# Maxima turned into another PSUM bank, first logits ahead of a norm's transposes, in a hybrid block

## The edit

In the trips the maxima are turned into `ffn_side` instead of `att_side`, which drops TensorE's wait for the residual of b+2 (`s_x1`). The transposes of `h1` of b+2, which go to the same bank, move behind the first group of transposed logits and wait for the copy of the maxima (`s_ms`). VectorE does the third unit-half of the second FFN (`hidden`, k = 2) ahead of `normalise(1, b + 2)` instead of behind it. GpSimd waits for that norm before it starts the low half of the second FFN's first unit. At the beginning VectorE makes the low half of the first norm ahead of the whole quantisation of the gate weights, and eight filler matmuls stand where twelve stood.

```diff
 # GpSimd, trip
                 if rec:
                     norm_rstd(1, b + 2)
+
+                    pool.wait_ge(s_h[1], b * TT + 3 * TT)
                 hidden_low(1, b - 1, 0)
 # ScalarE
-            def max_turned(q):
+            def max_turned(q, src=att_side):
                 act.wait_ge(s_mt, q + 1)
-                a.copy(nmax_t[:, :], att_side[0:3 * H, 0:P].bitcast(BF16)).then_inc(s_ms, 1)
+                a.copy(nmax_t[:, :], src[0:3 * H, 0:P].bitcast(BF16)).then_inc(s_ms, 1)
...
                 tanh(1, b - 1, 1)
-                max_turned(b)
+                max_turned(b, ffn_side)
                 biased(b + 1, 0)
 # VectorE, beginning
-            quantise(1, (0,))
             low(1, 0)
-            quantise(1, (1, 2, 3))
+            quantise(1, (0, 1, 2, 3))
 # VectorE, trip
-                hidden(1, b - 1, (1,))
+                hidden(1, b - 1, (1, 2))
                 if rec:
                     normalise(1, b + 2, x1)
-                hidden(1, b - 1, (2, 3))
+                hidden(1, b - 1, (3,))
 # TensorE, beginning
             total(1)
-            stay_busy(12)
+            stay_busy(8)
             transpose_norm(1, 0)
 # TensorE, trip (turn_max takes its output bank as an argument)
                 project(b + 1, 0)
-                if rec:
-                    pe.wait_ge(s_x1, b + 3)
-                turn_max(b)
+
+                turn_max(b, ffn_side)
                 project(b + 1, 1)
                 up_gate(1, b - 1, (4,))
-                if rec:
-                    pe.wait_ge(s_hi[2], b + 2)
-                    transpose_norm(1, b + 2)
                 pe.wait_ge(s_qkb, b * 2 + 4)
                 logits_t(b, 0, odd)
+                if rec:
+                    pe.wait_ge(s_ms, b + 1)
+                    transpose_norm(1, b + 2)
                 up_gate(1, b - 1, (5,))
```

More of the change, by code:

```diff
@@ L1288, in scores, with turn_max @@
                 ins.then_inc(s_s, 1)
-            def turn_max(q):
+            def turn_max(q, out=att_side):
                 pe.wait_ge(s_mp, q * 4 + 4)
@@ L1293, in turn_max @@
                 for t in range(TT):
-                    ins = t_.transpose(att_side[0:3 * H, t * P // 2:(t + 1) * P // 2].bitcast(BF16),
+                    ins = t_.transpose(out[0:3 * H, t * P // 2:(t + 1) * P // 2].bitcast(BF16),
                                        nmax_p[:, t].rearrange("p a h -> p (a h)"), ident_b[:, :])
```

## The computation

```python
x = x + recurrence(layernorm(x))           # complex diagonal states, scan over time, skip by D
x = x + ffn(layernorm(x), W_up, W_gate, W_down)
x = x + attention(layernorm(x))            # logits, causal mask, softmax over keys, Wo
x = x + ffn(layernorm(x), W_up, W_gate, W_down)

def ffn(x, W_up, W_gate, W_down):          # each w: clip(round(w / s), -1, 1) * s, s = mean|w|
    return (silu(x @ wu.T) * (x @ wg.T)) @ wd.T
```

## Where the time went without the edit

| what | value |
|---|---|
| device time, median of 3 runs | 410.29 us (410.24 to 411.95) |
| the profiled execution: its own time / its span | 410.13 us / 408.4 us |
| TensorE matmul (PE) busy | 377.5 us, 92% |
| VectorE (DVE) busy | 352.1 us, 86% |
| ScalarE (ACT) busy | 175.8 us, 43% |
| GpSimd (POOL) busy | 197.4 us, 48% |
| chain that ended last | DVE 38%, PE 33%, issue 11%, POOL 8% |

### One profiled run, no edit

One profiled execution on the slowest core, in us unless ns is written; L12 is line 12 of the kernel. 1 busy time (PEld: TensorE's weight loads), 2 busy tenths in 40 slices (PEclk: granted clock), 3 DMA queues, 4 the chain that ended last, 5 costly groups with the idle time before them and its releaser, 6 DMA issues.

```text
span 408.4 us, 8750 instructions
## 1 busy us (share of the span) xinstructions
PE 377.5 (92%) x3205; PEld 286.0 (70%) x3205; DVE 352.1 (86%) x691; ACT 175.8 (43%) x290; POOL 197.4 (48%) x256
## 2 busy tenths in 40 slices
PE   6988988789999999999999999999999999988987
PEld 2455666556876888678876888688866877565575
DVE  7889798878999999899989998999988875987755
ACT  3873241281339141843257134814174326603523
POOL 5226345175436761677328642675257432821623
PEclk9999999999999999999999999999999999999999
DMA  6900193076007610391009300660029001820000
GB/s 189 344 9 0 30 127 50 10 98 83 2 2 91 68 53 2 51 108 51 0 2 124 55 26 2 83 71 27 2 44 115 28 2 37 107 42 2 2 28 26
DMA packets 22732, 22.39 MB, mean 55 GB/s; under 512 B 2603, under 2 KB 22187, under 8 KB 22699
## 3 DMA queue, kind: packets, MB, share of 16 engines
q1 hardware_dynamic: 22702, 21.99, 33.1%
HBM read 7.08 MB, written 2.10 MB: 22 GB/s over the span
## 4 chain that ended last, share of the span: by engine, by line
DVE 38%; PE 33%; issue 11%; POOL 8%; ACT 4%; DMA 3%; SPq 1%; DVEq 1%; POOLq 0%; ACTq 0%
PE ffn_ps L1226 8%; PE ffn_side L1239 6%; DVE h L746 5%; DVE nmax L864 5%; DVE nmax L867 4%; DVE up L794 4%; POOL pexp L435 3%; PE att_side L1343 3%; PE att_side L1330 3%; PE att_ps L1258 3%; DVE hid L799 2%; PE att_ps L1251 2%; DVE stats L735 2%; DMA k_even<-parts 2%; ACT pexp L580 2%
## 5 line engine op out<-in xcount | busy, mean ns | idle before, releaser
L417 POOL TENSOR_TENSOR hid_lo<-hid,hid_hi 128x512 f16<-128x512 f32 x63 | 74.4, 1184 | 73.0 <-ACT hid_hi L553 58.5
L548 ACT ACTIVATE th<-ffn_ps,k_tanh 128x512 f32<-128x512 f32 x64 | 44.5, 695 | 81.8 <-PE ffn_ps L1226 59.1
L435 POOL TENSOR_SCALAR_AFFINE_SELECT pexp<-pexp 128x512 f32<-128x512 f32 x64 | 54.0, 870 | 23.2 <-ACT pexp L580 23.1
L794 DVE SCALAR_TENSOR_TENSOR up<-th,ffn_ps 128x512 f32<-128x512 f32 x64 | 43.4, 678 | 12.2 <-ACT th L548 12.0
L580 ACT ACTIVATE pexp<-att_ps 128x1024 f32<-128x1024 f32 x64 | 48.9, 827 | 4.2 <-PE att_ps L1307 4.2
L553 ACT CAST hid_hi<-hid 128x512 f16<-128x512 f32 x60 | 37.6, 627 | 28.8 <-PE ffn_side L1239 14.3
L799 DVE SCALAR_TENSOR_TENSOR hid<-up,ffn_ps 128x512 f32<-128x512 f32 x64 | 43.8, 684 | 4.0 <-PE ffn_ps L1226 0.4
L1239 PE MATMUL ffn_side<-wd_q,hid_hi 128*128 128x256 f16 x192 | 43.5, 273 | 1.9 <-DVE wd_q L983 1.5
L392 POOL TENSOR_SCALAR vs<-mv 128x2 f32<-128x2 f32 x32 | 6.5, 203 | 78.0 <-DVE mv L740 51.1
L1239 PE MATMUL ffn_side<-wd_q,hid_lo 128*128 128x256 f16 x192 | 43.4, 272 | 0.0
L864 DVE TENSOR_REDUCE nmax<-att_ps 128x4 f32<-128x1024 f32 x30 | 36.6, 1220 | 1.7 <-PE att_ps L1275 1.6
(11 more groups left out here) (222 smaller groups left out, 888.5 us busy)
## 6 DMA issues: line engine op xcount, KB each, us to landing
w_f<-parts SPq DMA_DIRECT2D x48, 128.0 KB, 4.8
q_even<-parts SPq DMA_DIRECT2D x24, 128.0 KB, 4.4
k_even<-parts SPq DMA_DIRECT2D x24, 128.0 KB, 5.8
xin<-in_x SPq DMA_DIRECT2D x8, 256.0 KB, 2.8
out<-x SPq DMA_DIRECT2D x7, 256.0 KB, 2.2
w_f<-in_w_up SPq DMA_DIRECT2D x1, 1024.0 KB, 8.1
w_f<-in_w_gate SPq DMA_DIRECT2D x1, 1024.0 KB, 10.2
w_f<-in_w_down SPq DMA_DIRECT2D x1, 1024.0 KB, 12.7
```

The source lines that it names most:

```text
L417: g.tensor_tensor(hid_lo[:, 2 * u:2 * u + 2], hid[:, u % 2], hid_hi[:, 2 * u:2 * u + 2], ALU.subtract).then_inc(s_hlo[f], 1)
L435: g.affine_select(out=blocks, in_=blocks, compare_op=ALU.is_ge, fill=0.0, base=0, pattern=[[0, HG], [1, P]], channel_multiplier=-1).then_i ...
L548: a.activation(th[:, u % 2], ffn_ps[2 * u % 3][:, :], ACT.Tanh, scale=k_tanh[:, 0:1]).then_inc(s_th[f], 1)
L794: v.scalar_tensor_tensor(up1[:, u % 2], th[:, u % 2], 1.0, ffn_ps[k % 3][:, :], ALU.add, ALU.mult).then_inc(s_up1[f], 1)
```

## Measured

Slower: a run takes 0.71% more time than it did.

The changed kernel takes 412.76 us (median of 14 runs) against 410.31 us (median of 14 runs of the kernel before, timed beside it). By these medians it is slower by 2.45 us, or 0.60%. The ratio of the runs is 1.0071 with a 95% interval of 1.0043 to 1.0098. The profiled execution took 412.15 us, the shortest of the fourteen, and its span is 410.4 us, 2.0 us longer than before.

The account below looks back on a forecast made before the run. It took trips to be bound by the start of b's first exponentials on ScalarE; five trips at +0.4 us (+2.0) and +0.2 at the beginning gave +2.2 us, less a little for slack: 412.0 us, range 409.4 to 413.2.

Parts of the forecast that it names:

- main path: In five trips, logits, transposes and ScalarE's copy run ahead of b's first exponentials: about 0.4 us lost each, +2.0 us.
- discount: A little taken off the +2.2 us sum for slack further on, giving 412.0 us.
- The start of the first exponentials sets the trip, and the copy ahead of it takes the gain: On ScalarE, b's first exponentials bound the trip; the transposed norm's copy still precedes them, at 213.16 less about 0.1, against 212.62.
- The norm ends about 0.65 us earlier: VectorE's norm of b+2: filling 0.50 us idle and holding GpSimd back should end it near 210.95.
- The logits start near 211.1, held by the biased keys, and the earlier maxima are off this path: TensorE's logits wait for biased keys ending at 211.03, not the norm, starting near 211.1 instead of 211.94; earlier maxima don't matter.
- Logits 0.67, transposes 0.76 and copy 0.59 us in a row: 0.4 us lost a trip: TensorE's logits and transposes, then ScalarE's copy, end at 213.16 less about 0.1, against 212.62; five trips give +2.0 us.
- The beginning costs 0.2 us: Before the gate weights are done, the copy ends at 23.60 while VectorE was free at 23.43: +0.2 us.
- I take off a little for slack further on: A reduction of unstated size from the +2.2 us sum before the predicted 412.0 us.
- The sum: Five trips' +2.0 us and the beginning's +0.2 us: +2.2 us in all, before the slack.
- The rival, 407.0 us, if the order hardly mattered: The norm's 0.65 us comes through in all five trips: 407.0 us; faster by over 0.5% had chance 0.15.

## Looking back

### Why the prediction was right in its main path and wrong in its discount

The main cause of the 2.45 us: the transposes of the next sequence's norm were put behind the first logits on TensorE, while ScalarE still has to copy them before it may start the exponentials. With the transposes put back ahead of the logits, and everything else of the change kept, the kernel took 406.96 us instead of 412.76; with the new order as the only change it took 413.61 us instead of 410.5. With ScalarE's copy moved behind the first exponentials instead, the changed kernel took 409.44 us.

Times within a trip are read below from the third of the five trips that prepare a norm, and those of the changed kernels are shifted so that the trip's fourth group of maxima starts at 204.41 us as in the kernel before.

- *The start of the first exponentials sets the trip, and the copy ahead of it takes the gain.* This was right. The first exponentials of the five trips that prepare a norm start 0.52, 0.91, 1.26, 1.73 and 2.02 us later than before, and the span is 2.0 us longer.
- *The norm ends about 0.65 us earlier.* It did so by 0.84 us within the trip. The whole difference is its duration, 0.73 us instead of 1.58, once GpSimd waits for it; the idle time of 0.50 us ahead of it, filled by a step of the second FFN, let that step be done early, but the norm started no sooner.
- *The logits start near 211.1, held by the biased keys, and the earlier maxima are off this path.* They started at 211.18, but what came last in that trip were the rows of maxima, which a DMA carries into the query stack: it landed 2.69 us after its issue, 0.14 us behind the keys. So the earlier maxima were on the path, and the time came out right by luck: the new bank let the DMA be issued 0.29 us earlier, and with the old bank and the new order the logits started at 211.46.
- *Logits 0.67, transposes 0.76 and copy 0.59 us in a row: 0.4 us lost a trip.* From the start of the logits to the exponentials the row took 1.79 us, where the sum had 1.96. The exponentials started 0.35 us later within the trip, and a trip became 0.38 us longer.
- *The beginning costs 0.2 us.* VectorE's first step on the units of the first FFN came 0.23 us later, at 27 us, and 0.15 of that was left at 85 us; with the old beginning the changed kernel took 412.52 us, which can't be told from 412.76.
- *"I take off a little for slack further on."* This is the step that failed. The sum stood at +2.2 us, 412.5, and the prediction went down by 0.5 us to 412.0 and held a change within 0.5% the likeliest. There was no slack of that size: beyond the 0.15 us from the beginning, the five trips lost 0.37, 0.39, 0.35, 0.47 and 0.29 us, and all of it reached the end. The profiled executions differ by 2.0 us, 0.2 less than the sum because its terms were a little large, and the medians by 2.45 us, 0.60%. No row had shown slack; ScalarE ran almost without a gap behind the exponentials, which spoke against it. The 0.4 us between the spans and the medians comes from which executions were profiled: the one of the changed kernel lies 0.61 us below its median, the one of the kernel before 0.18 below. Why executions of one kernel differ isn't explained.
- *The rival, 407.0 us, if the order hardly mattered.* The order matters: it costs 3.1 us as the only change (413.61 against 410.5) and 5.8 us beside the rest of the change (412.76 against 406.96). But the gain that the rival named was real: with the old order it came through, at 406.96 us. How it divides among GpSimd's wait, VectorE's order and the other bank wasn't tried. As an estimate from the starts of the logits (211.46 with the old bank and 211.18 with the new), some 0.3 of the 0.8 us that a trip gains there is the bank's.

The change thus joined a gain of 3.5 us with an order that costs more than it. The rest of the change brings its 3.5 us while the transposes stay in front, where they fill the time in which TensorE waits for the rows of maxima anyway; behind the logits it brings 0.85 us (412.76 against 413.61).

### What to carry to other kernels

When work is pulled forward on one engine, look at the fixed order of the engine that consumes it: a consumer that must first take something else now produced later gains nothing and can lose. Put short work that another engine needs into a wait that exists anyway, and not behind what ends that wait. When the sum by rows comes out on one side, take slack off only where a row shows an idle time that would absorb it.

### What the runs showed of the hardware

Holding GpSimd back moved a slowdown more than it removed it. Beside GpSimd's 128x512 subtraction the norm's pair took 1.58 us instead of 0.73; in the kernel after the subtraction meets VectorE's 128x1024 cast instead, which took 1.37 us in the third trip that prepares a norm against 0.69 in the same trip of the kernel before, and 1.163 us on the mean of seven against 0.688. That cast ended at 213.57, 0.55 us after GpSimd's end at 213.02. The Trainium skill, page "SBUF — State Buffer", section "Who interferes with whom", says of the pair of ports that both engines share: "only the shared port pair causes contention, and it's an exclusive lock." The trace agrees: most of the cast's 0.69 us comes after GpSimd's end, as if it had been held until then, and a neighbouring VectorE step on PSUM (the hidden product at 211.60) kept its 0.68 us. What counts is therefore which VectorE instruction meets GpSimd's: the norm was on the chain of waits, the cast is not on it in that trip.

The DMA of 24 KB from SBUF to SBUF took 2.69 us from issue to landing, and in the changed trip the logits waited for it. The Trainium skill, page "DMA: Bandwidth & Descriptors", section "Anatomy of one DMA — SWDGE (gpsimd) path", puts the fixed cost of a DMA issued from GpSimd at about 2.0 us. No run here issues a DMA from GpSimd; the one here was issued by SyncE and took 0.7 us more than that, and no run varied its size.
